# The rank-16 product of a two-layer residual kernel as one 256-column matmul per batch

## The edit

y's stack gets four blocks instead of three: three times the high part and, as the fourth, the low part, in one stationary operand of 112 columns. One matmul multiplies it by N's high and low part side by side (256 columns). In the first 128 columns of the bank the three blocks hold yh'Nh and the fourth yl'Nh; in the second 128, the first three hold yh'Nl. ScalarE rounds 112 rows into zt. VectorE replaces the third block by (yh'Nh - its rounded value) + yh'Nl, in two dependent operations. The closing matmul has 115 rows instead of 99, with B's high part loaded a fourth time. scratch_b keeps two parts of B instead of three. VectorE writes y's low part once (16 columns) instead of three times (48).

```diff
     WIDE = HALF + RANK
     QUAD = 32
-    STACK = 2 * QUAD + RANK
-    ROWS = 3 * QUAD + 3
+    STACK = 3 * QUAD + RANK
+    ROWS = STACK + 3
     N = 7
...
     OUTS = [(C11, E_, 0, 0), (C12, E_, 1, 1), (C22, O_, 1, 0), (C21, O_, 0, 1)]
-    scratch_b = nc.dram_tensor("scratch_b", (3, ADAPTERS, RANK, O), FP32, kind="Internal").ap()
+    scratch_b = nc.dram_tensor("scratch_b", (2, ADAPTERS, RANK, O), FP32, kind="Internal").ap()
     scratch_v = nc.dram_tensor("scratch_v", (ADAPTERS, 3, O), FP32, kind="Internal").ap()
...
         u2 = sb("u2", [C, HALF], FP32)
         y_part = sb("y_part", [C, 2, RANK], FP32)
-        y = sb("y", [C, 2, 2, 3 * QUAD], F32R)
+        y = sb("y", [C, 2, 4 * QUAD], F32R)
         zt = sb("zt", [P, 2, D], F32R)
+        z_rest = sb("z_rest", [P, D], FP32)
         ident = sb("ident", [P, P], FP32)
...
         def thrice(ap):
-            return ap.rearrange("c (q r) -> c q r", r=QUAD)[:, :, 0:RANK]
+            return ap.rearrange("c (q r) -> c q r", r=QUAD)[:, 0:3, 0:RANK]
...
                 a = adapter_of(2 * j + p)
                 s = subject_of(2 * j + p)
-                for q in range(3):
+                for q, part in enumerate((HI, LO, HI, HI)):
                     sp.dma_start(plain(b_now[QUAD * q:QUAD * q + RANK, p, :]),
-                                 scratch_b[q, bass.ds(a, 1)].rearrange("a r o -> (a r) o")).then_inc(b_loaded[p], 16)
-                sp.dma_start(plain(b_now[3 * QUAD:ROWS, p, :]), scratch_v[bass.ds(a, 1)].rearrange("a r o -> (a r) o")).then_inc(b_loaded[p], 16)
-                sp.dma_start(plain(zt[3 * QUAD:ROWS, p, :]), scratch_bias[bass.ds(s, 1)].rearrange("s r d -> (s r) d")).then_inc(b_loaded[p], 16)
+                                 scratch_b[part, bass.ds(a, 1)].rearrange("a r o -> (a r) o")).then_inc(b_loaded[p], 16)
+                sp.dma_start(plain(b_now[STACK:ROWS, p, :]), scratch_v[bass.ds(a, 1)].rearrange("a r o -> (a r) o")).then_inc(b_loaded[p], 16)
+                sp.dma_start(plain(zt[STACK:ROWS, p, :]), scratch_bias[bass.ds(s, 1)].rearrange("s r d -> (s r) d")).then_inc(b_loaded[p], 16)
...
             load_a(1)
             sp.wait_ge(b_lo, 1)
-            for q, part in enumerate((HI, LO, HI)):
-                sp.dma_start(scratch_b[q].rearrange("a r o -> (a r) o"), o_sb[:, part, :]).then_inc(b_kept, 16)
+            for part in (HI, LO):
+                sp.dma_start(scratch_b[part].rearrange("a r o -> (a r) o"), o_sb[:, part, :]).then_inc(b_kept, 16)
             sp.wait_ge(v_lo, 1)
             for r, part in enumerate((HI, LO, HI)):
                 sp.dma_start(scratch_v[:, r, :], plain(b_now[0:ADAPTERS, part, :])).then_inc(v_kept, 16)
-            sp.wait_ge(b_kept, 48)
+            sp.wait_ge(b_kept, 32)
             sp.wait_ge(v_kept, 48)
...
             def high_y_odd(j):
                 act.wait_ge(yo_ready, j + 1)
-                copy(thrice(y[:, O_, HI]), y_part[:, 1:2, :].to_broadcast([C, 3, RANK])).then_inc(y_hi, 1)
+                copy(thrice(y[:, O_]), y_part[:, 1:2, :].to_broadcast([C, 3, RANK])).then_inc(y_hi, 1)
             def high_y_even(j):
                 act.wait_ge(done, N * j + 4)
-                copy(thrice(y[:, E_, HI]), BANKS[X][:, 0:1, Q:Q + RANK].to_broadcast([C, 3, RANK])).then_inc(y_hi, 1)
+                copy(thrice(y[:, E_]), BANKS[X][:, 0:1, Q:Q + RANK].to_broadcast([C, 3, RANK])).then_inc(y_hi, 1)
...
             def low_y_even(j):
                 dve.wait_ge(g_hi, 4 * j + 1)
-                minus(thrice(y[:, E_, LO]), BANKS[X][:, 0:1, Q:Q + RANK].to_broadcast([C, 3, RANK]), plain(thrice(y[:, E_, HI]))).then_inc(y_lo, 1)
+                minus(y[:, E_, 3 * QUAD:STACK], BANKS[X][:, 0, Q:Q + RANK], plain(y[:, E_, 0:RANK])).then_inc(y_lo, 1)
             def low_y_odd(j):
                 dve.wait_ge(y_hi, 2 * j + 2)
-                minus(thrice(y[:, O_, LO]), y_part[:, 1:2, :].to_broadcast([C, 3, RANK]), plain(thrice(y[:, O_, HI]))).then_inc(y_lo, 1)
+                minus(y[:, O_, 3 * QUAD:STACK], y_part[:, 1, :], plain(y[:, O_, 0:RANK])).then_inc(y_lo, 1)
             def low_z(j, p):
                 dve.wait_ge(z_hi, 2 * j + p + 1)
-                minus(zt[2 * QUAD:STACK, p, :], OUT[2 * QUAD:STACK, p, 0:D], plain(zt[2 * QUAD:STACK, p, :])).then_inc(z_lo, 1)
+                rows = slice(2 * QUAD, 2 * QUAD + RANK)
+                minus(z_rest[rows, :], OUT[rows, p, 0:D], plain(zt[rows, p, :])).then_inc(z_left, 1)
+                dve.wait_ge(z_left, 2 * j + p + 1)
+                plus(zt[rows, p, :], OUT[rows, p, D:2 * D], z_rest[rows, :]).then_inc(z_lo, 1)
...
                 pe.wait_ge(y_lo, 2 * j + p + 1)
                 pe.wait_ge(n_lo, 2 * j + p + 1)
-                for n, (a, b) in enumerate(PASSES):
-                    last = nc.tensor.matmul(OUT[0:STACK, p, 0:D], y[:, p, a, 0:STACK], n_now[:, p, b, :], start=(n == 0), stop=(n == 2))
-                last.then_inc(z_done, 1)
+                nc.tensor.matmul(OUT[0:STACK, p, 0:2 * D], y[:, p, 0:STACK], n_now[:, p].rearrange("c a d -> c (a d)"), start=True, stop=True).then_inc(z_done, 1)
             def output(j, n, parts):
                 which, p, h, b = OUTS[n]
                 pe.wait_ge(g_lo, 4 * j + which + 1)
                 for m, (gs, ns) in enumerate(PASSES):
                     nc.tensor.matmul(OUT[:, b, :], n_now[:, p, ns, :], g[:, which, gs, :], start=(m == 0), stop=False)
-                pe.wait_ge(b_loaded[p], 16 * 5 * parts)
+                pe.wait_ge(b_loaded[p], 16 * 6 * parts)
                 nc.tensor.matmul(OUT[:, b, :], zt[0:ROWS, p, :], b_now[0:ROWS, p, HALF * h:HALF * (h + 1)], start=False, stop=True).then_inc(out_done, 1)
```

More of the change, by code:

```diff
@@ L170, in conditional_residual @@
         z_hi = sem("z_hi")
+        z_left = sem("z_left")
         z_lo = sem("z_lo")
@@ L697, in _ @@
                 nc.vector.memset(plain(ones[:, part, :]), value).then_inc(cleared, 1)
-            nc.vector.memset(plain(y[:, :, :, :]), 0.0).then_inc(cleared, 1)
+            nc.vector.memset(plain(y[:, :, :]), 0.0).then_inc(cleared, 1)
             nc.vector.memset(plain(zt[:, :, :]), 0.0).then_inc(cleared, 1)
```

## The program it belongs to

```python
# x: (128, 128, 1024); w: one of 8 (128, 128) weights and a bias (128) for each batch
x = x + einsum('bct,bcd->bdt', x, w[subjects]) + bias[subjects][:, :, None]
# W: (1024, 1024); A: (8, 16, 1024), B: (8, 1024, 16), scalings: (8)
H = einsum('btd,od->bto', x, W)
xa = einsum('btd,brd->btr', x, A[adapter_idx])          # rank 16
delta = einsum('btr,bor->bto', xa, B[adapter_idx]) * scalings[adapter_idx][:, None, None]
out = x + H + delta
```

## The kernel as it stood

| what | value |
|---|---|
| median of 3 runs | 1619.38 us (1618.97 to 1619.83) |
| profiled execution: time, span | 1619.84 us, 1618.0 us |
| PE busy / weight loads | 1574.9 us (97%) / 1459.1 us (90%) |
| DVE / ACT / POOL busy | 989.9 us (61%) / 755.4 us (47%) / 337.4 us (21%) |
| chain that ended last | PE 95%, DVE 2%, DMA 1%, issue 1% |
| of it, L809 / L848 / L850 / L841 | 79% / 11% / 4% / 2% |
| mean granted TensorE clock | 0.995 |
| DMA | 185.04 MB, 33.9% of the 16 engines' span |

### Profiler output for the unedited kernel

The page is one execution under the profiler, slowest core; times in us unless marked ns, Lnnn a source line. Parts: engine busy times, 40 slices in busy tenths (PEclk is TensorE's granted clock), DMA queues, the critical chain, the costliest instruction groups (busy, mean ns, idle before and its releaser), DMA issues.

```text
span 1618.0 us, 36919 instructions
## 1 busy us (share of the span) xinstructions
PE 1574.9 (97%) x10678; PEld 1459.1 (90%) x10678; DVE 989.9 (61%) x1637; ACT 755.4 (47%) x1755; POOL 337.4 (21%) x535
## 2 busy tenths in 40 slices
PE   4599999999999999999999999999999999999998
PEld 4499999999999999999999999999999999999997
DVE  7665665665655656656656656656656656655663
ACT  4344444444444444444444444444444444444443
POOL 4221121121121121121221221221221221221220
PEclk9899999999999999999999999999999999999999
DMA  4233333333333333333333332333333333333331
GB/s 163 82 139 106 115 123 106 114 123 106 113 124 106 113 125 105 115 125 104 115 125 103 116 124 104 116 121 105 118 118 107 118 116 110 116 115 112 113 127 68
DMA packets 91782, 185.04 MB, mean 114 GB/s; under 512 B 16586, under 2 KB 49764, under 8 KB 91772
## 3 DMA queue, kind: packets, MB, share of 16 engines
q1 hardware_dynamic: 91772, 184.92, 33.9%
HBM read 116.07 MB, written 68.79 MB: 114 GB/s over the span
## 4 chain that ended last, share of the span: by engine, by line
PE 95%; DVE 2%; DMA 1%; issue 1%; ACT 0%; SPq 0%; POOL 0%; DVEq 0%; POOLq 0%
PE bank L809 79%; PE bank L848 11%; PE bank L850 4%; PE bank L841 2%; DVE w_narrow L608 1%; DVE raw_w L608 0%; DMA raw_w<-wt_dram 0%; DVE xs L608 0%; DVE w_wide L608 0%; DMA scratch_v<-b_now 0%; DVE s L611 0%; DVE s_raw L608 0%; DVE w_first L608 0%; PE bank L902 0%; DVE raw_ab L734 0%
## 5 line engine op out<-in xcount | busy, mean ns | idle before, releaser
L809 PEld LDWEIGHTS bank<-w_wide,xs 128*128 128x128 f32 x4608 | 599.5, 190 | 34.2 <-DVE xs L608 8.7
L809 PE MATMUL bank<-w_wide,xs 128*128 128x272 f32 (+1 forms) x4608 | 616.9, 286 | 12.6 <-DVE s L611 8.2
L809 PE MATMUL bank<-w_narrow,xs 128*128 128x512 f32 (+1 forms) x3072 | 569.4, 338 | 1.4 <-DVE w_narrow L608 1.4
L809 PEld LDWEIGHTS bank<-w_narrow,xs 128*128 128x128 f32 x3072 | 469.1, 190 | 62.3 <-issue 1.6
L809 PE MATMUL bank<-w_first,xs 128*128 128x288 f32 (+1 forms) x1536 | 217.4, 291 | 16.9 <-POOL w_wide L358 16.9
L848 PE MATMUL bank<-g,n_now 128*128 128x512 f32 x768 | 219.9, 394 | 0.2 <-DVE zt L608 0.2
L809 PEld LDWEIGHTS bank<-w_first,xs 128*128 128x128 f32 x1536 | 200.4, 190 | 16.9 <-issue 16.9
L608 DVE TENSOR_TENSOR xs<-x_raw,xs 128x512 fp32r<-128x512 f32 x256 | 193.1, 754 | 10.4 <-ACT xs L423 3.7
L367 POOL TENSOR_TENSOR n_raw<-n_raw,ident 128x128 f32<-128x128 f32 x128 | 92.4, 740 | 441.6 <-DMA n_raw<-w_dram 441.6
L608 DVE TENSOR_TENSOR xs<-s_raw,xs 128x512 fp32r<-128x512 f32 x192 | 140.3, 731 | 67.5 <-ACT xs L423 67.4
L423 ACT ACTIVATE o_sb<-bank 128x512 f32<-128x512 f32 x256 | 151.4, 592 | 58.6 <-PE bank L850 58.6
(11 more groups left out here) (72 smaller groups left out, 1086.6 us busy)
## 6 DMA issues: line engine op xcount, KB each, us to landing
x_raw<-xt_dram SPq DMA_DIRECT2D x128, 512.0 KB, 3.3
out_dram<-o_sb SPq DMA_DIRECT2D x128, 512.0 KB, 2.7
b_now<-scratch_b SPq DMA_DIRECT2D x384, 64.0 KB
a_raw<-at_dram SPq DMA_DIRECT2D x128, 64.0 KB, 2.3
n_raw<-w_dram SPq DMA_DIRECT2D x128, 64.0 KB, 1.9
raw_w<-wt_dram SPq DMA_DIRECT2D x4, 1024.0 KB, 7.1
b_now<-scratch_v SPq DMA_DIRECT2D x128, 12.0 KB
zt<-scratch_bias SPq DMA_DIRECT2D x128, 1.5 KB
```

Source lines behind the costliest of these rows:

```text
L809: last = nc.tensor.matmul(to, xs[:, i, a, k, :], moving, start=(FIRST[i] and k == 0 and n == 0), stop=(k == KC - 1 and n == 2), skip_group ...
```

## Forecast, written ahead of the run

The prediction took TensorE, busy 97% of the span, to bound the kernel. From 1619.4 us it subtracted 10.6 us for z, with nothing added for the other terms, giving 1608.8 us, range 1606.0 to 1612.5 us.

## Timing with the edit

New time over old: 0.9907, so faster.

The kernel takes 1604.56 us (median of 6 runs, 1603.76 to 1605.00), against 1619.51 us before: 0.9907 of the time, 95% interval 0.9897 to 0.9917, that is 14.95 us less (13.4 to 16.7). The profiled execution has a span of 1602.3 us, 15.7 us less than before. The granted TensorE clock isn't the reason: from 98.3 to 1589 us it is 1.00, the full 2.4 GHz, in both profiles.

A forecast was written before the change was run, and what follows sets the result against it.

The forecast's parts named there:

- The direction and the place: TensorE's instruction stream: what the change takes from it comes back, unless a new wait appears; faster by over 0.2%, chance 0.90.
- z's term: z on TensorE: one 256-column matmul (0.117 us) replaces three taking 0.20 us; 0.083 us a batch back, 10.6 us in all.
- The additional rows and bytes: Closing matmul and DMA queues: more rows cost nothing; B's 16 additional rows are 64 KB a batch on queues a third full.
- VectorE's second operation: VectorE, per batch: about 0.29 us plus some 0.06 us of waiting, unseen by TensorE; last batch under 0.5 us once.
- the slack: Behind z of batch E: y_part addition begins about 0.2 us later; over 1 us remains before z of batch O.
- The way to a slower kernel that the prediction named: VectorE's addition lands on TensorE's path each pair: 0.35 us by 64 pairs, 22.4 us, making 1631 us; slower, chance 0.04.

## Looking back

### Why the prediction was right in direction and wrong in size

**The direction and the place were right.** The prediction said that TensorE's own stream bounds the kernel and that what leaves it comes back. The kernel got 14.95 us faster (ratio 0.9907, 0.9897 to 0.9917), and the profiled span fell by 15.7 us. A pair of batches fell from 24.320 to 24.067 us, 0.253 us by 63 pairs = 15.9 us, and the end gave 0.3 us back. The granted TensorE clock was 1.00 throughout these pairs before and after.

**The step that failed is the size of z's term.** z is the 128-column product of a batch that the change remakes, and its saving was put at 0.083 us a batch, 10.6 us in all, read as 0.20 us from the start of z to the start of the following matmul, less 0.117 us for one matmul of 256 columns. Both of these readings hold: 0.20 became 0.12. But the start of the following matmul isn't where z's cost ended. Twelve untouched matmuls behind z took 1.51 us before and 1.46 after, and the difference lies between the first and the second of them: 0.18 us before, 0.12 after. The first is recorded as started 0.06 us into its own weight load of 0.11 us, so the rest of that load fell outside the reading. So z's three short passes cost about 0.25 us a batch, not 0.20, and the saving is 0.253 / 2 = 0.127 us a batch, 16.2 us by 128 batches as an upper sum. With it, and with 0.3 us back at the end, the sum would have been 1619.4 - 16.2 + 0.3 = 1603.5 us; with 0.083 us it was 1608.8 us, and 1604.56 us lies below the lower bound of 1606.0 us. No reason was given for the width of the range, and it had no room for 5.6 us (128 times 0.044) more at this step.

**The main cause of the measured gain is the weight loads that are no longer exposed.** Each matmul here has its own stationary operand, and its load is exposed where TensorE has to wait for it, hidden where the matmul ahead lasts longer. In the kernel before, the loads of z started 0.07 us apart and the next block product's load took 0.11 us to the one behind it, while the 128 moving columns ahead of each stream in 0.053 us. The loads, not the columns, set the pace: 80 stationary columns 0.07 us, 112 columns 0.09 to 0.10 us, 128 columns 0.11 us. One matmul of 256 moving columns lasts 0.12 us and hides the load of 128 columns behind it. So 0.07 + 0.07 + 0.11 = 0.25 us of loads gave way to 0.12 us of one matmul. Three runs show it. In the kernel before, with z's stationary operands widened from 80 to 128 columns by zeros and nothing else changed, the time rose by 11.0 us (1630.76 against 1619.71 us, interval of the ratio 1.0051 to 1.0085); 2 x 0.042 us by 128 is 10.8 us. In the same run z's first load, behind a long matmul, was widened too and took no longer (0.12 us to the next one before, 0.11 us then). In the kernel after, with the operand widened from 112 to 128 columns, the time stayed (1604.38 us; a pair 24.053 us). And with the wide matmul split into two of 128 columns, the rest of the change kept, the kernel took 1614.64 us, 10.1 us more than the kernel after, though it streamed the same columns.

The Trainium skill's page "TensorE: Matmul & The Clock Gate", section "LDWEIGHTS (loading the stationary operand)", puts a load at its columns divided by 1.2, in ns, whatever its rows: 67, 93 and 107 ns for 80, 112 and 128 columns. The distances here, 0.07, 0.09 to 0.10 and 0.11 us, agree; the rows of these loads were 128 throughout. The same page of the Trainium skill, section "Back-to-back issue gap", says that in a stream of loads and matmuls the spacing is set by both of them, which these runs show too. By that figure of the Trainium skill for the loads, an estimate of what the change takes away is two loads of 80 columns and one of 128 (67 + 67 + 107 = 241 ns) less one 256-column matmul as the trace has it (121 ns): 0.12 us by 128, 15.4 us.

**The additional rows and bytes cost nothing that shows, as said.** The closing matmul took 400 ns with 115 rows and 398 ns with 99; the DMA queues' share rose from 33.9% to 36.1%, and TensorE's one wait on them, ahead of the first output, is 3.4 us and was 4.5. No run tried these two by themselves.

**VectorE's second operation stays off the path, as said, though the slack shrank more than put down.** The change makes the third block of z in two VectorE operations instead of one, and the addition that makes y of the pair's second batch (y_part) stands behind them. From the start of the next pair's first matmul to that addition there were 805.65 - 805.45 = 0.20 us before; now there are 822.51 - 821.90 = 0.61. That first matmul in the kernel before, then the whole stretch in the kernel after:

```profile
805.45 1.05 PE L809 MATMUL bank<-w_first,xs 128*128 128x288 f32 x7
```

```profile
821.79 0.29 DVE L610 TENSOR_TENSOR z_rest<-bank,zt 16x128 f32<-16x128 f32 x1
821.90 2.40 PE L814 MATMUL bank<-w_first,xs 128*128 128x288 f32 x18
...
822.11 0.29 DVE L613 TENSOR_TENSOR zt<-bank,z_rest 16x128 fp32r<-16x128 f32 x1
822.51 0.17 DVE L613 TENSOR_TENSOR y_part<-bank,y_part 128x16 f32<-128x16 f32 x1
...
823.20 0.17 DVE L610 TENSOR_TENSOR y<-y_part,y 128x16 fp32r<-128x16 f32 x1
...
824.14 0.28 PE L846 MATMUL bank<-n_now,y 128*112 128x256 f32 x1
```

The second block goes from z's low part of batch E, the first of a pair, to z of batch O, the second. The addition was to come 0.2 us later and comes 0.4 us later. The second operation began 0.03 us behind the end of the first, where 0.06 us had been put without a row behind it. y's low part is still complete at 823.37 us, 0.77 us ahead of z's matmul, which was 1.15 us before. The prediction's "over 1 us" of remaining slack was that figure from before the change, without the delay of 0.2 us that it had just put down. With the second operation taken out (y's high part by N's low part left out of z) the kernel took 1604.36 us, and a pair 24.067 us, the same. Only the last pair shows it: its wait for the last z fell from 1.01 to 0.71 us when the operation was out. The way to a slower kernel that the prediction named didn't come about.

**What stays open.** The 256-column matmul's 0.12 us is longer than 256 / 2.4 GHz = 0.107 us, here and in all block products; what makes up the difference wasn't tried. And 15.9 us less 0.3 us is 15.6 us against 14.95 us measured, which lies within the interval of 13.4 to 16.7 us, so nothing smaller was looked for.

### What to carry to other kernels

Cost a short matmul by the distance between the starts of weight loads, which in these runs is the longer of two: the load of the stationary columns, and the streaming of the matmul ahead of it. Read on past the group until the distances are the usual ones again, since the last load behind a short matmul belongs to the neighbour and is charged to its line. Where a product is made in several passes with few moving columns, putting the passes side by side as moving columns or stacked as stationary columns takes away whole loads, and here it paid more than the columns that it saved.

### What the runs showed of the hardware that was not expected

- A load's recorded duration (150 ns for 80 columns, 190 for 128) isn't what it costs: exposed loads start 0.07 and 0.11 us apart, and a load behind a 256-column matmul starts 0.12 us ahead of the next one whether it has 80 or 128 columns.
- 128 more moving columns in each of 128 matmuls, 0.053 us each at 2.4 GHz, cost 2.6 us in place of 6.8 us, because the matmul behind had been waiting for its stationary operand.
- Zero columns in a stationary operand, which add nothing to the result, cost 11.0 us where two of three loads were exposed (48 columns more in each) and nothing where the load was hidden (16 columns more; also 48 more in the third, hidden load).
- A matmul's recorded start can lie ahead of the end of its own load: 803.94 us, with the load begun at 803.88 and the next one at 803.99. So the rest of an exposed load shows as a longer distance to the matmul behind.
